# A hybrid layer on eight cores: C's broadcast in four pieces, a conversion in two, five out-projection blocks loaded steps ahead, and attention's exponential by heads

## Chip, cores and metric

One Trainium2 chip, all 8 cores. Each core runs the same program on one of 8 sequences of 2048 tokens with 1024 features, and the cores exchange nothing. The metric is the device time in microseconds (us) of the slowest core.

## What is computed

One layer on x [8, 2048, 1024], four residual blocks in a row, each on a layer norm of its input:

```
x = x + mamba(norm(x))
x = x + mlp(norm(x))
x = x + attention(norm(x))
x = x + mlp(norm(x))

mamba:   xb, zb = split(x @ in_proj_w)             # 2 x 2048 channels
         xb = silu(causal_conv4(xb) + conv_b); zb = silu(zb)
         dt, B, C = split(xb @ x_proj_w)           # 128, 16, 16
         dt = softplus(dt @ dt_proj_w + dt_proj_b)
         h  = exp(dt * A) * h + dt * B * xb        # 16 states, over time
         y  = sum(h * C, states) + xb * D
         out = (y * zb) @ out_proj_w
mlp:     w -> mean(|w|) * sign(w);  w2 @ gelu(w1 @ x + b1) + b2
attention: in each token the 16 heads attend to one another
         (the softmax is over heads: each token has 16 x 16 scores)
```

## The kernel before, in words

**Stages.** The program runs the four blocks one after another: the mamba block until about 1564 us, the first MLP until 2020, attention until 2413, the second MLP until the end. Five engines have an instruction list each, run it in order, and wait for one another by semaphores. SyncE (SP) issues nearly all DMAs, in one list of its own; GpSimd (POOL) issues those that convert float32 weights to bfloat16 in HBM.

**Mamba.** The 2048 tokens are done in four quarters of 512 (`q`), each quarter in 16 steps (`s`, 64 in all) of 128 channels, and each step in 8 pairs (`p`; `P` counts 512 pairs), a pair being two of the 16 states. A pair takes: ScalarE, two decays (line 1381); TensorE, the input products in `inp` (line 1195); VectorE, two scans of 512 (line 1531). Two pairs, a quad `J`, then take one product with C on GpSimd in `hc` (line 993), preceded by a small copy of the carry (line 988), and the sum over states on TensorE in `sum_y` (line 1219). The scan writes one of four buffers `hh`. TensorE's list at pair P is: `inp(P + 1)`, at even P `sum_y` of the quad two pairs back, then the side work of the pair.

**Side work.** `MambaPlan` deals the other work out to the pairs in a fixed order, which all engines follow: in-projection blocks (`z` and `xa`, line 1108), the convolution (`xc`, line 1122), `x_proj` (`xp`, line 1134) which yields dt, B and C, out-projection of the quarter before (`o0`, `o8`, line 1162), statistics and normalisation of the next quarter (`st`, `ap`). Weight blocks are loaded up to three items ahead: three buffers `wi` of 256 KB for the in-projection, two buffers `wo` of 512 KB for the out-projection. The work of quarter q + 1 up to `x_proj` is done in steps 4 to 14 of quarter q. `x_proj` ends in step 14 of the quarter before, at its fifth pair, and `bt` follows at the sixth (P = 117, 245, 373, kept as `bt_at`). ScalarE then copies B and C to `bcr`; in `share_c` SyncE writes C to `c_hbm`, waits for it (`m_bs`), and loads it back broadcast over 128 partitions, 2 MB, into one of two buffers `cbc`. Behind it SyncE's list has the load of block `z` 15 of the quarter (`z` 31, 47 later), a load or store of the D diagonals, block `z` 16, and, with step 16, the loads for the statistics. From `bt` on GpSimd makes the next quarter's B diagonals in four parts, one behind the `hc` of every second pair (`b_diagonals`, line 964).

**Opening.** Quarter 0's in-projection reads its 16 `xa` blocks as float32 into `stage`; GpSimd converts each (line 952) and SyncE stores the result to `ip_bf` for the later quarters (`keep_wi`, semaphores `m_ws`). A buffer `wi` can be written again only when its store has landed. Behind the conversion of block 12 GpSimd issues the DMA that converts rows 2048 to 2559 of the in-projection weights in HBM (`cast_in(4, 0, 512)`, semaphore `m_c4`); the loads of `z` blocks 0 to 3 wait for it (`load_wi`). Six more such DMAs of 256 rows follow during steps 0 to 3. Quarter 0's C is loaded by `share_c(0)`; GpSimd waits for it ahead of pair 0 (`m_cb0`).

**End of mamba.** After the last pair VectorE gates, then normalises the first half of the result for the MLP (`ap` 4 and 5, lines 1457 and 1461), while TensorE does the 8 out-projection blocks of the last quarter. The outro's list is: `ap` 4 in 8 parts, blocks 0 to 3 with their residual additions (line 1518), half of `ap` 5, block 4, the other half of `ap` 5, blocks 5 to 7. Blocks 0 and 1 are loaded in step 63; block m waits for a buffer until block m - 2 is done (`pe_out`). The first weight rows for the MLP's magnitudes (`fetch_magnitude`) are issued behind the loads of blocks 6 and 7. Then (`ld_r2`) SyncE waits for the last part of `ap` 5 and loads 2 MB of x, and behind it the MLP's further weights. The MLP's first four weight blocks are loaded and signed (line 1910) steps ahead. Its list on ScalarE is: signs of blocks 4 and 5, GELU 0 (line 1932), GELU 1, two squares for a norm (line 1700), and TensorE has the norm's matmul (line 1742) behind its first six column groups.

**Attention.** The 2048 tokens are done in 8 windows `w` of 256, each in 4 groups `g`, 32 in all; a group holds 8 tiles of 128 rows (head and token) with 128 scores each. For each group TensorE makes scores into two PSUM banks (`sc`), VectorE takes the maximum of each row over 128 scores (line 2330), subtracts it (line 2334) into `ee`, ScalarE takes the exponential of all 1024 elements (line 2257), VectorE sums (line 2342), takes the reciprocal (line 2345) and multiplies (line 2348); TensorE transposes (line 2179) and multiplies with V (line 2192). Between them stand the projections of the next window, Q, K and V in blocks (line 2131): Q blocks are copied out by ScalarE (line 2248), K and V blocks by VectorE (line 2319). `AttnPlan` fixes one order for all engines. For a group with Q and K blocks it is: scores of g + 1, 5 projections, exponential of g + 1, V tokens of g (TensorE line 2170, ScalarE's copy line 2263), 3 projections, product with V of g - 1, softmax's end of g + 1, transposes of g. Projections, V tokens, transposes, products and the output projection (line 2210) share four PSUM banks in turn; TensorE waits for the copy that frees one.

## Time and profile before

| | |
|---|---|
| time, median of 3 runs | 3024.07 us (2872.25, 3024.07, 3110.18) |
| profiled execution, its own time | 2869.88 us |
| its span, slowest core (core 4) | 2868.3 us |
| spans of the 8 cores | 2842.1 to 2868.3 us |
| granted TensorE clock, mean of a core | 0.927 to 0.934 of full |
| busy: TensorE (PE) | 2357.0 us, 82% |
| VectorE (DVE) | 1837.1 us, 64% |
| ScalarE (ACT) | 1786.0 us, 62% |
| GpSimd (POOL) | 1408.5 us, 49% |
| chain that ended last | TensorE 53%, VectorE 15%, ScalarE 13%, issue 11%, DMA 5%, GpSimd 1% |

How to read it: a busy share is an average over stages that have different limits. Times in the profile count from the first instruction of the core. The chain of waits is followed back from the last instruction, at each step to what released it. The cores agree within 1%, so core 4 stands for all of them.

### The profile page before, as it was taken

Reading aid. Unit: us, or ns where it says so; the run is one execution under the profiler, and the core shown is the slowest. Engines: PE = TensorE matmul, PEld = TensorE weight load, DVE = VectorE, ACT = ScalarE, POOL = GpSimd, SP = SyncE. Lnnn points to the kernel's source line nnn. Section 1 sums busy time; section 2 is a strip of 40 time slices with the busy share of each in tenths; the row PEclk is TensorE's granted clock in tenths of the full one; section 3 lists DMA queues with packets and bytes.
Section 4 is the critical chain, followed back from the end, with each engine's and each line's share of the span. In section 5 each row is a group of like instructions: output and inputs, shape, how many; then the busy total and the mean of one; then the engine's idle time right before and its main releaser. Section 6 shows DMA issues by size and latency. Waiting matters only on the chain.

```text
span 2868.3 us, 47945 instructions; the slowest of 8 cores (2842.1 to 2868.3 us)
## 1 busy us (share of the span) xinstructions
PE 2357.0 (82%) x16098; PEld 1128.2 (39%) x16340; DVE 1837.1 (64%) x1900; ACT 1786.0 (62%) x2520; POOL 1408.5 (49%) x737
## 2 busy tenths in 40 slices
PE   6657887688866888676666999999878887999999
PEld 2223332233322333232222444444656653444444
DVE  3479997899979999899996554330467673300000
ACT  3467996688866888677871753753343435744643
POOL 2368998699986999888882100200280144100000
PEclk8878998899988999898888999999999998999999
DMA  7644534553344444341116676233101112222234
GB/s 198 154 109 91 110 77 113 127 124 88 70 110 127 119 106 92 91 120 45 60 39 196 201 235 198 71 115 90 45 9 46 28 50 81 73 78 77 74 96 146
DMA packets 131582, 292.35 MB, mean 102 GB/s; under 512 B 16944, under 2 KB 25584, under 8 KB 129152
## 3 DMA queue, kind: packets, MB, share of 16 engines
q1 hardware_dynamic: 127168, 254.37, 29.9%
q0 software_dynamic: 4176, 34.90, 7.6%
q8 instruction: 138, 2.26, 0.3%
q14 instruction: 100, 0.82, 0.1%
HBM read 295.74 MB, written 57.90 MB: 123 GB/s over the span
## 4 chain that ended last, share of the span: by engine, by line
PE 53%; DVE 15%; ACT 13%; issue 11%; DMA 5%; POOL 1%; SPq 0%; DVEq 0%; ACTq 0%; another core or an unknown queue 0%; POOLq 0%
PE ps L2065 15%; PE ps L2048 15%; DVE X L1531 11%; ACT AR L1381 8%; PE ps L2131 5%; PE ps L1108 4%; PE ps L1219 3%; PE ps L2210 2%; DMA AR<-ip_bf 2%; PE ps L1195 2%; ACT L1381 2%; ACT L1365 1%; PE ps L1162 1%; POOL AR L993 1%; PE ps L1122 1%
## 5 line engine op out<-in xcount | busy, mean ns | idle before, releaser
L1531 DVE TENSOR_TENSOR_SCAN X<-AR,ps 128x512 bf16<-128x512 f32 x1024 | 1201.1, 1245 | 79.5 <-PE ps L1195 53.9
L993 POOL TENSOR_TENSOR AR<-X 128x2048 bf16<-128x2048 bf16 x256 | 1040.4, 4064 | 48.4 <-DVE X L1531 48.4
L1381 ACT ACTIVATE AR<-AR 128x512 f32<-128x512 f32 x1024 | 652.3, 711 | 34.8 <-DVE X L1531 34.0
L1195 PE MATMUL ps<-AR 64*128 64x128 bf16 x4096 | 218.0, 230 | 286.9 <-DVE X L1531 271.2
L2048 PE MATMUL ps<-AR 128*128 128x512 bf16 x2008 | 444.0, 379 | 3.9 <-DVE X L1518 1.3
L2065 PE MATMUL ps<-AR 128*128 128x512 bf16 x2007 | 440.4, 379 | 2.1
L2010 DVE TENSOR_TENSOR X<-AR,X 128x512 f32<-128x512 f32 x64 | 43.5, 692 | 471.9 <-ACT AR L1950 471.9
L1910 ACT ACTIVATE AR<-AR 128x1024 bf16<-128x1024 bf16 x256 | 258.4, 1047 | 128.3 <-DMA AR<-w1c 73.5
L1108 PE MATMUL ps<-X,AR 128*128 128x512 bf16 x1001 | 270.5, 415 | 54.0 <-DMA AR<-ip_bf 23.5
L1195 PEld LDWEIGHTS ps<-AR 64*128 64x128 bf16 x4096 | 131.7, 99 | 459.7 <-issue 458.8
L1219 PE MATMUL ps<-AR 128*128 128x512 bf16 x961 | 291.4, 426 | 18.3 <-issue 10.2
L2048 PEld LDWEIGHTS ps<-AR 128*128 128x128 bf16 x2048 | 200.1, 98 | 245.0 <-issue 5.5
L2065 PEld LDWEIGHTS ps<-AR 128*128 128x128 bf16 x2048 | 200.3, 98 | 241.7 <-issue 0.5
L1659 POOL TENSOR_TENSOR AR<-X 128x512 f32<-128x512 f32 x10 | 12.6, 1264 | 568.2 <-DVE X L2010 334.8
L1932 ACT ACTIVATE AR<-ps,AR 128x1024 bf16<-128x1024 f32 x128 | 153.8, 1203 | 115.0 <-PE ps L2048 108.1
L2131 PE MATMUL ps<-AR 128*128 128x256 bf16 x1536 | 188.3, 283 | 21.7 <-DVE AR L2319 9.7
L1950 ACT ACTIVATE AR<-ps,AR 128x512 f32<-128x512 f32 x64 | 46.3, 773 | 225.4 <-PE ps L2065 216.8
L1108 PEld LDWEIGHTS ps<-X,AR 128*128 128x128 bf16 x1024 | 102.9, 105 | 198.0 <-issue 106.3
L2131 PEld LDWEIGHTS ps<-AR 128*128 128x128 bf16 x1536 | 152.2, 101 | 49.7 <-issue 25.9
L1219 PEld LDWEIGHTS ps<-AR 128*128 128x128 bf16 x1024 | 91.3, 105 | 129.0 <-issue 54.8
L1372 ACT ACTIVATE AR<-ps 128x512 bf16<-128x512 bf16 x64 | 38.2, 597 | 149.2 <-PE ps L1179 149.2
L1162 PE MATMUL ps<-AR 128*128 128x512 bf16 x496 | 119.5, 385 | 9.9 <-DMA AR<-op_bf 7.4
(143 smaller groups left out, 2452.2 us busy)
## 6 DMA issues: line engine op xcount, KB each, us to landing
AR<-w1c SPq DMA_DIRECT2D x128, 256.0 KB, 2.7
AR<-w SPq DMA_DIRECT2D x64, 512.0 KB, 4.7
AR<-w2c SPq DMA_DIRECT2D x128, 256.0 KB, 3.4
AR<-ip_bf SPq DMA_DIRECT2D x112, 256.0 KB, 4.1
AR<-x_fm SPq DMA_DIRECT2D x80, 256.0 KB, 5.5
AR<-op_bf SPq DMA_DIRECT2D x32, 512.0 KB, 5.6
AR<-cdg SPq DMA_DIRECT2D x48, 256.0 KB, 3.3
X<-ip_pk SPq DMA_DIRECT2D x16, 512.0 KB, 5.9
```

Source lines behind the costliest of these rows:

```text
L993: gp.e.tensor_tensor(out=flat(C.hc[J % 2]).rearrange("p (k e) -> p k e", k=2), in0=C.hh[J % 4], in1=C.cbc[q % 2][:, 2 * j:2 * j + 2, :], o ...
L1108: f = pe.e.matmul(b, C.wi[n % 3][:, k, :], C.xn[q % 2][k], start=(k == 0), stop=(k == 7))
L1162: f = pe.e.matmul(b, C.wo[n % 2][:, k, :], C.yz[(16 * q + k) % NYZ], start=(k == 0), stop=(k == 15))
L1195: f = pe.e.matmul(C.bank(2 * (P % 2) + h)[:, tb * 128:tb * 128 + 128], C.vT[s % 2][64 * h:64 * h + 64, tb * 128:tb * 128 + 128], C.dg[q % ...
L1219: f = pe.e.matmul(C.py, C.ident[:], C.hc[J % 2][:, n, :], start=False, stop=(j == 3 and n == 3))
L1381: act.e.activation(out=C.dec[P % 4][:, n, :], in_=C.dtt[s % 2], func=AF.Exp, scale=C.av[:, c, 2 * p + n:2 * p + n + 1]).then_inc(S["act_ex ...
L1531: f = ve.e.tensor_tensor_scan(out=C.hh[J % 4][:, P % 2, n * TQ:(n + 1) * TQ], data0=C.dec[P % 4][:, n, :], data1=b[:, :, n], initial=0.0 i ...
L1910: act.e.sign(out=w, in_=w).then_inc(S["act_sign"], 1)
L1932: act.e.activation(out=C.hact[:, m, :], in_=C.pair(2 * ((40 * (hx % 2) + m) % 3)), func=AF.Gelu, scale=C.al1_t[:, m:m + 1], bias=C.b1_t[:, ...
L2048: i = pe.e.matmul(pairs[m][:, ch * 512:ch * 512 + 512], C.wu[n % NW][:, k, :], xn[ch][:, k, :], start=(k == 0), stop=(k == 7))
L2065: i = pe.e.matmul(b[:, ch * 512:ch * 512 + 512], C.wu[n % NW][:, k, :], C.hact[:, kk, ch * 512:ch * 512 + 512], start=(kk == 0), stop=(kk ...
L2131: f = pe.e.matmul(b[:, 0:256], C.wts[i][:, j, k * 128:k * 128 + 128], C.xu(w)[:, k, :], start=(k == 0), stop=(k == 7))
```

## The change

Four edits are made together.

- *C's broadcast.* `share_c` is cut into `write_c` (the store to `c_hbm` and the wait for it) and four loads of 512 KB, each for one quad's states. For quarter 0 all four are issued where the one was. For the other quarters the first is issued there, and the others at the end of the next three pairs after `bt` in SyncE's list. GpSimd waits for all four (64 for 16).
- *The conversion.* Behind block 12 only rows 2048 to 2175 are converted (`m_c4`, enough for `z` block 0); rows 2176 to 2559 (`m_c4b`) follow at GpSimd's pair 1.
- *The out-projection of the last quarter.* Blocks 2 to 6 get buffers of their own, in `xbs` tiles 4 to 19 and `yz` tiles 0 to 3, and are loaded at steps 54, 56, 58, 62 and 55. Block 7 uses a `wo` buffer. Both first magnitude rows are issued behind block 7's load.
- *Attention's exponential.* VectorE's maximum is written negated, into one of two tiles `mx`. The subtraction is gone. ScalarE does eight activations of 2 x 64 elements per group, straight from PSUM, each with its column of `mx` as the bias. TensorE's scores wait for the exponential of two groups before (`act_ee`) and not for the subtraction.

```
@@ Chip @@
+        self.wo_late = [v.rearrange("p a (b c) -> p (a b) c", c=128)
+                        for v in [xbs[:, 4 * j:4 * j + 4, :]
+                                  for j in range(1, 5)] + [yz[:, 0:4, :]]]
...
-        self.mx = al([128, 8], F32)
+        self.mx = [al([128, 8], F32) for _ in range(2)]
@@ module @@
+LATE_WO = {54: 2, 55: 6, 56: 3, 58: 4, 62: 5}
+def wo_ring(q, m):
+    if q < NQ - 1 or m < 2:
+        return 8 * q + m
+    return 8 * q + 2 if m == 7 else None
@@ sp_mamba @@
-                n = 8 * q + m
+                n = wo_ring(q, m)
+                if n is None:
+                    continue
...
-                if q == NQ - 1 and m >= 6:
-                    fetch_magnitude(sp, C, m - 6)
+                if q == NQ - 1 and m == 7:
+                    fetch_magnitude(sp, C, 0)
+                    fetch_magnitude(sp, C, 1)
...
             elif kind == "xp" and it[2] == 1 and it[4] == 16:
-                share_c(it[1])
+                write_c(it[1])
+                for r in range(4 if it[1] == 0 else 1):
+                    share_c(it[1], r)
...
-            sp.wait_ge(f"m_c{m // 4}", 16 if m < 20 else 32)
+            sp.wait_ge("m_c4" if m == 16 else "m_c4b" if m < 20
+                       else f"m_c{m // 4}", 16 if m < 20 else 32)
...
+    def share_c(q, r):
         sp.dma(f"m_cb{q % 2}",
-               C.cbc[q % 2].rearrange("p k (s t) -> p k s t", s=2),
-               rows.rearrange("(k s) t -> k s t", s=2).unsqueeze(0)
-               .broadcast_to([128, 8, 2, TQ]))
+               C.cbc[q % 2][:, 2 * r:2 * r + 2, :]
+               .rearrange("p k (s t) -> p k s t", s=2),
+               c_rows(q).rearrange("(k s) t -> k s t", s=2)
+               [2 * r:2 * r + 2].unsqueeze(0)
+               .broadcast_to([128, 2, 2, TQ]))
+    def late_wo(m):
+        if m < 6:
+            sp.wait_ge("pe_dd", 48 + 4 * (m - 2))
+            sp.wait_ge("gp_v", 48 + 4 * (m - 2))
+        else:
+            sp.wait_ge("pe_out", 8 * (NQ - 1))
+        sp.dma("m_wo2", flat(C.wo_late[m - 2]),
+               d["op_bf"][m * 128:(m + 1) * 128, :])
...
         if p == 0:
             diagonal_d(s)
+            if s in LATE_WO:
+                late_wo(LATE_WO[s])
...
         for i in range(3):
             side(M.side[P, i])
+        for n in range(1, NQ):
+            if 0 < P - M.bt_at[n] < 4:
+                share_c(n, P - M.bt_at[n])
@@ gp_mamba @@
                 if n == 12:
-                    cast_in(4, 0, 512)
+                    cast_in("4", 4 * 512, 128)
...
-        if p in (1, 5) and 1 <= i < 7:
+        if P == 1:
+            cast_in("4b", 4 * 512 + 128, 384)
+        elif p in (1, 5) and 1 <= i < 7:
...
-        gp.wait_ge(f"m_cb{q % 2}", 16 * (q // 2 + 1))
+        gp.wait_ge(f"m_cb{q % 2}", 64 * (q // 2 + 1))
@@ pe_mamba: out_proj @@
+        if n is None:
+            w = C.wo_late[m - 2]
+            pe.wait_ge("m_wo2", 80)
...
@@ pe_attn: scores @@
-        pe.wait_ge("ve_ee", g - 1)
+        pe.wait_ge("act_ee", g - 1)
@@ act_attn @@
     def exponent(g):
-        act.wait_ge("ve_ee", g + 1)
-        act.e.activation(out=C.ee, in_=C.ee,
-                         func=AF.Exp).then_inc(S["act_ee"], 1)
+        s = g % 2
+        ps = C.pair(2 * s).rearrange("p (r t k) -> p t r k", r=2, t=8)
+        ee = C.ee.rearrange("p t (r k) -> p t r k", r=2)
+        act.wait_ge("ve_mx", g + 1)
+        act.wait_ge("ve_aa", g)
+        for t in range(8):
+            f = act.e.activation(out=ee[:, t], in_=ps[:, t], func=AF.Exp,
+                                 bias=C.mx[s][:, t:t + 1])
+        f.then_inc(S["act_ee"], 1)
@@ ve_attn: maxima @@
         ve.wait_ge("pe_sc", g + 1)
-        ve.e.tensor_reduce(out=C.mx, in_=ps, axis=AX.XY,
-                           op=ALU.max).then_inc(S["ve_mx"], 1)
-        ve.wait_ge("ve_mx", g + 1)
-        ve.wait_ge("ve_aa", g)
-        ve.e.tensor_tensor(
-            out=C.ee.rearrange("p t (r k) -> p t r k", r=2), in0=ps,
-            in1=C.mx.unsqueeze(2).unsqueeze(3)
-            .broadcast_to([128, 8, 2, 64]),
-            op=ALU.subtract).then_inc(S["ve_ee"], 1)
+        ve.wait_ge("act_ee", g - 1)
+        ve.e.tensor_reduce(out=C.mx[s], in_=ps, axis=AX.XY, op=ALU.max,
+                           negate=True).then_inc(S["ve_mx"], 1)
```

## Rows read from the trace of the kernel before

**Rows 1.** Windows of core 4: start:end, length, busy us by engine (count), PE clock, DMA, GB/s.
```profile
2020.00:2413.00 393.00, 323.62 (x4002) 232.37 (x4010) 253.39 (x333) 156.91 (x240) 143.31 (x92) 0.93 0.14 42
```

**Rows 2.** Chain that ended last, in order of time: start, length, what.
```profile
80.88 14.79 DMA ip_bf<-AR
...
439.71 10.68 DMA AR<-ip_bf
...
1154.31 9.79 DMA AR<-ip_bf
```

**Rows 3.** Timeline 76 to 116 us: start, length, instruction [idle before, releaser].
```profile
95.78 1.04 POOL L952 CAST AR<-X 128x1024 bf16<-128x1024 f32 x1 [12.11 <-DMA ip_bf<-AR]
...
96.97 3.57 PE L1108 MATMUL ps<-X,AR 128*128 128x512 bf16 x8 [6.64 <-POOL AR L952]
...
102.58 1.89 PE L1108 MATMUL ps<-X,AR 128*128 128x512 bf16 x8
```

**Rows 4.** Waits of VectorE at the three quarter boundaries (440:475, 790:830, 1150:1180): total, times, longest.
```profile
DVE X L1531 <- PE ps L1195: 7.0, 1, 7.0
...
DVE X L1531 <- PE ps L1195: 9.2, 1, 9.2
...
DVE X L1531 <- PE ps L1195: 7.7, 1, 7.7
```

**Rows 5.** Timeline 430 to 480 us, around the first boundary.
```profile
437.61 3.77 ACT L1381 ACTIVATE AR<-AR 128x512 f32<-128x512 f32 x6
...
459.75 0.19 POOL L988 CAST AR<-X 128x4 f32<-128x4 bf16 x1 [2.64 <-DVE X L1531]
...
476.04 4.79 DVE L1531 TENSOR_TENSOR_SCAN X<-AR,ps 128x512 bf16<-128x512 f32 x4 [2.32 <-POOL AR L993]
```

**Rows 6.** Waits of TensorE from 1524 to 1600 us: total, times, longest.
```profile
PE ps L1162 <- DMA AR<-op_bf: 7.4, 5, 2.1
```

**Rows 7.** Timeline 1530 to 1590 us: last out-projection and the MLP's start.
```profile
1539.38 7.07 PE L1162 MATMUL ps<-AR 128*128 128x512 bf16 x31 [2.10 <-DMA AR<-op_bf]
...
1555.73 0.38 SPq L86 DMA_DIRECT2D X<-x  x1
...
1571.89 1.06 ACT L1910 ACTIVATE AR<-AR 128x1024 bf16<-128x1024 bf16 x1 [2.21 <-DMA AR<-w1c]
...
1577.22 0.89 PE L1742 MATMUL ps<-AR 128*128 128x512 bf16 x2 [2.94 <-ACT AR L1700]
```

**Rows 8.** Groups by line, 2020 to 2413 us: count, busy, mean ns, idle before.
```profile
L2334 DVE TENSOR_TENSOR AR<-ps,AR 128x1024 f32<-128x1024 f32 x32 | 39.2, 1225 | 5.8 <-DVE AR L2330 5.7
...
L2257 ACT ACTIVATE AR<-AR 128x1024 f32<-128x1024 f32 x32 | 33.7, 1054 | 71.4 <-DVE AR L2334 71.4
...
L2248 ACT ACTIVATE AR<-ps,AR 128x256 bf16<-128x256 f32 x64 | 29.9, 473 | 57.0 <-PE ps L2131 56.8
```

**Rows 9.** The page's groups by line, whole kernel.
```profile
L1381 ACT ACTIVATE AR<-AR 128x512 f32<-128x512 f32 x1024 | 652.3, 711 | 34.8 <-DVE X L1531 34.0
...
L1365 ACT ACTIVATE AR<-ps,AR 128x512 f32<-128x512 f32 x64 | 43.9, 687 | 0.8
...
L964 POOL TENSOR_TENSOR AR<-AR 128x1024 bf16<-128x1024 bf16 x12 | 22.8, 1897 | 0.0
```

**Rows 10.** Waits of TensorE in attention, 2020 to 2413 us: total, times, longest.
```profile
PE ps L2170 <- DVE AR L2319: 16.9, 11, 4.5
PE ps L2131 <- DVE AR L2319: 9.7, 6, 2.4
```

**Rows 11.** Timeline of one group of attention, from 2319 us.
```profile
2319.16 0.47 ACT L2248 ACTIVATE AR<-ps,AR 128x256 bf16<-128x256 f32 x1 [1.27 <-PE ps L2131]
...
2319.86 0.44 PE L2170 MATMUL ps<-AR 64*64 64x64 bf16 x16 [0.80 <-DVE AR L2319]
...
2320.48 0.58 ACT L2263 ACTIVATE AR<-ps 128x512 bf16<-128x512 bf16 x1
...
2322.95 0.42 PE L2192 MATMUL ps<-AR 128*64 128x128 bf16 x8
```

More of the change, by code:

```diff
@@ L40 @@
     *(f"m_al{i}" for i in range(4)),
-    "m_wi0", "m_wi1", "m_wi2", "m_wo0", "m_wo1", "m_cd0", "m_cd1",
+    "m_wi0", "m_wi1", "m_wi2", "m_wo0", "m_wo1", "m_wo2", "m_c4b", "m_cd0", "m_cd1",
     "m_dd0", "m_dd1", "f_o",
@@ L65 @@
     "ve_al1", "ve_al2", "act_sign", "pe_w1", "act_gelu", "pe_w2", "act_w2", "ve_x",
-    "act_bq", "pe_qkv", "act_q", "ve_k", "ve_v", "pe_sc", "ve_mx", "ve_ee",
+    "act_bq", "pe_qkv", "act_q", "ve_k", "ve_v", "pe_sc", "ve_mx",
     "act_ee", "ve_sm", "ve_aa", "pe_vtok", "act_vtok", "pe_at", "act_at",
@@ L233, in mamba_buffers @@
         self.hi = self.cwh.rearrange("p c (h j) -> p c h j", h=2)
-        self.yz = [al([128, TQ], BF16) for _ in range(NYZ)]
-        self.xbs = [al([128, TQ], BF16) for _ in range(NXB)]
+        yz = al([128, NYZ, TQ], BF16)
+        xbs = al([128, NXB, TQ], BF16)
+        self.yz = [yz[:, i, :] for i in range(NYZ)]
+        self.xbs = [xbs[:, i, :] for i in range(NXB)]
+        self.wo_late = [v.rearrange("p a (b c) -> p (a b) c", c=128)
+                        for v in [xbs[:, 4 * j:4 * j + 4, :]
+                                  for j in range(1, 5)] + [yz[:, 0:4, :]]]
         self.wi = [al([128, 8, 128], BF16) for _ in range(3)]
@@ L912, in diagonal_d, with c_rows, write_c @@
             sp.dma(f"m_dd{i}", flat(C.ddg[i]), rows)
-    def share_c(q):
-        rows = d["c_hbm"][(q % 2) * 16:(q % 2) * 16 + 16, :]
+    def c_rows(q):
+        return d["c_hbm"][(q % 2) * 16:(q % 2) * 16 + 16, :]
+    def write_c(q):
         sp.wait_ge("act_bcr", q + 1)
-        sp.dma("m_bs", rows, C.bcr[16:32, :])
+        sp.dma("m_bs", c_rows(q), C.bcr[16:32, :])
         sp.wait_ge("m_bs", 16 * (q + 1))
         sp.wait_ge("gp_hc", 64 * (q - 1))
+    def share_c(q, r):
         sp.dma(f"m_cb{q % 2}",
-               C.cbc[q % 2].rearrange("p k (s t) -> p k s t", s=2),
-               rows.rearrange("(k s) t -> k s t", s=2).unsqueeze(0)
-               .broadcast_to([128, 8, 2, TQ]))
+               C.cbc[q % 2][:, 2 * r:2 * r + 2, :]
[11 more added lines that the diff above has]
+               d["op_bf"][m * 128:(m + 1) * 128, :])
     sp.dma("m_cpk", C.cpk, d["cpk"])
@@ L996, in hc, with cast_in @@
             op=ALU.mult).then_inc(S["gp_hc"], 1)
-    def cast_in(b, r, n):
-        gp.dma(f"m_c{b}", d["ip_bf"][b * 512 + r:b * 512 + r + n, :],
-               d["ip_pk"][b * 512 + r:b * 512 + r + n, :])
+    def cast_in(name, r, n):
+        gp.dma(f"m_c{name}", d["ip_bf"][r:r + n, :], d["ip_pk"][r:r + n, :])
     def cast_out(m):
@@ L1019, in gp_mamba @@
     side(M.intro)
-    gp.wait_ge("m_cb0", 16)
+    gp.wait_ge("m_cb0", 64)
     gp.dma("m_mask", d["onehc"], d["oneh"])
@@ L1025, in gp_mamba @@
         i = 2 * s + (p == 5)
-        if p in (1, 5) and 1 <= i < 7:
-            cast_in(5 + (i - 1) // 2, (i - 1) % 2 * 256, 256)
+        if P == 1:
+            cast_in("4b", 4 * 512 + 128, 384)
+        elif p in (1, 5) and 1 <= i < 7:
+            cast_in(5 + (i - 1) // 2, 2304 + 256 * i, 256)
         elif p in (1, 5) and 7 <= i < 14:
@@ L1152, in out_proj @@
     def out_proj(kind, q, m):
-        n = 8 * q + m
+        n = wo_ring(q, m)
         name = ("o", q, m)
-        pe.wait_ge(f"m_wo{n % 2}", 16 * (n // 2 + 1))
+        if n is None:
+            w = C.wo_late[m - 2]
+            pe.wait_ge("m_wo2", 80)
+        else:
+            w = C.wo[n % 2]
+            pe.wait_ge(f"m_wo{n % 2}", 16 * (n // 2 + 1))
         pe.wait_ge("ve_yz", 16 * q + 16)
@@ L1161, in out_proj @@
         for k in range(lo, lo + 8):
-            f = pe.e.matmul(b, C.wo[n % 2][:, k, :],
+            f = pe.e.matmul(b, w[:, k, :],
                             C.yz[(16 * q + k) % NYZ], start=(k == 0),
```

## The prediction

> **What bounds the kernel now.** I read the stretches of the span first, then the chain of waits in order of time, then each engine's waits in the stretches that the change touches, and last the timelines there. The scan part lasts until about 1524 us. In it VectorE's scans set the pace, and GpSimd's products with C follow close behind. Both MLPs are TensorE at full clock, and nothing in the change touches them except the start of the first. Attention lasts 393 us, of which TensorE is busy 324, VectorE 253 and ScalarE 157 [rows 1]. The chain shows where a DMA holds everything: 14.8 us in the opening, and one load of an in-projection block of about 10 us at each of the three boundaries between quarters (first and last shown) [rows 2].
>
> **Part 1, the conversion in two (opening).** GpSimd converts weight block 14 only when the store that frees its buffer has landed. That store is in flight together with the 512-row conversion issued beside it. GpSimd sits idle 12.1 us for it, and TensorE 6.6 us behind GpSimd. TensorE's next eight matmuls then take 3.57 us, where the same eight take 1.89 us a little later [rows 3]. So the stall is worth at most 6.6 + 1.7 = 8.3 us. A quarter of the conversion stays. If the wait shrinks with the bytes, a quarter of GpSimd's 12.1 us, 3.0, is left, less than the 12.1 - 6.6 = 5.5 us that TensorE has in hand. Against that, other stores of the same kind are waited for too, so I leave 1.5 us and take **7 us**, between 3 and 8. The other 384 rows are issued by GpSimd at its second pair, behind one small product and ahead of its first large one. They are wanted by the load of block 17, and the queue of SyncE, which waits there, has only loads behind it that come when step 1 starts, some seven pairs later. I cost that at nothing; if this cover fails, the statistics of quarter 1 start late by what the conversion overruns.
>
> **Part 2, C in four pieces.** At each boundary SyncE issues 2 MB for C and right behind it the 256 KB block that TensorE wants next. TensorE stands in the in-projection, the products that feed the scan stand behind it in its queue, and VectorE is idle 7.0, 9.2 and 7.7 us, together 23.9 [rows 4]. Now only 512 KB are ahead. The wait's chain piece was 10.7 us for 2.25 MB [rows 2]; by bytes, 0.75 MB take 3.6, and with 1.5 us of it taken as fixed, 4.6. At the first boundary the block then lands 6.1 us earlier, and with the 1.7 us of slow matmuls that the idling costs [rows 3] this covers the 7.0. At the last it lands 9.8 - 4.6 = 5.2 us earlier, with the 1.7 again 6.9, so of the 7.7 about 1 us stays. SyncE issues pieces 1 and 2 directly behind that block and piece 3 behind the next, since none of them waits; they delay the block after it, which is wanted a step (about 19 us) later, and the loads of the statistics.
>
> What is late next is GpSimd. At a boundary it makes four B diagonals of 1.9 us each [rows 9], 7.6 us more than usual. In the stall it caught up: through the first one it idles only 2.64 us, and at 476 us VectorE waits 2.32 us for it [rows 5]. GpSimd may lag by about one group of four scans (4.79 us [rows 5]) before TensorE's sum, and behind it the scans, wait. So the first boundary can give at most 2.6 + 4.8 = 7.4 us, which just holds the 7.0, with no room for jitter. I take off 1.5 to 2 us at each boundary for this lag and the last 1 us: 23.9 - 3 x 1.6 - 1 = **18 us**. Bounds: 8 (the lag is not recovered) and 24. In quarter 0 the four pieces are issued one behind another and GpSimd waits for all; three more issues cost SyncE under half a microsecond each, in a wait that covers them: nothing, at most 2 us.
>
> **Part 3, five out-projection blocks early.** TensorE's waits for these blocks come to 7.4 us in five waits [rows 6], and all go. The loads sit in steps 54 to 62, on buffers last used steps before, and their waits are already met when SyncE comes to them. But this is not the gain. The MLP's first GELU stands in ScalarE's queue behind the sign of the sixth weight block, whose load lands at 1571.9 us [rows 7]. It was issued behind the 2 MB of x at 1555.7 us, and SyncE issues that after VectorE's last normalisation. Only the first two of the five waits, at most 2.1 us each, lie ahead of that half of the normalisation [rows 7]; so the 2 MB start about 2.4 us earlier, while TensorE arrives 7.4 us earlier. TensorE waits 2.94 us at 1577 us now [rows 7]; it would then wait about 8, and a wait as long leaves it at the lower clock for its next matmuls, as the 1.7 us of [rows 3] show. 2.4 - 1.7 is **1 us**; bounds -2 and 7.4.
>
> **Part 4, the exponential by heads.** VectorE loses 32 subtractions of 1.225 us, and the wait of about 0.17 us for its maximum ahead of each (5.7 us in all) [rows 8]: 1.4 us per group. ScalarE gets eight activations of 128 elements in place of one of 1.054 us. No such row exists. From PSUM with a bias, 256 elements take 473 ns [rows 8] and 512 take 687 [rows 9], so 0.84 ns an element and a fixed 259 ns: 366 ns for one. Back to back, six of 711 ns [rows 9] fill 3.77 us [rows 5], so each overlaps the next by 0.1 us. Eight take 8 x 0.27 + 0.1 = 2.2 us, 1.2 more than before. Bounds: 1.4 (overlap of 0.2) and 3.0 (no overlap). The Trainium skill, "ScalarE: Activation LUTs", section on the cost of a table load, gives 280 ns plus 0.833 ns an element with a pointer bias and an overlap of 93 ns. The trace agrees with it to 0.02 us per activation; by the page the eight take 2.4 us, and the sum below would lose 2 to 3 us.
>
> Where it pays: TensorE waits 16.9 + 9.7 = 26.6 us, 17 times, for VectorE's K and V outputs, which stand behind that subtraction [rows 10]. Each wait can give back up to 1.4 us, at most 23.8; some are shorter (0.80 [rows 11]), so 19 to 20. Where it costs: in groups with Q blocks ScalarE starts the exponential after its third Q output, ending at 2319.6 us in the group shown, not after the subtraction, so all of the longer duration is late. The V-token copy follows it at 2320.5, and TensorE's product with V wants that copy [rows 11]. The copy would end at about 2322.4, and TensorE, 0.8 us ahead of now, would ask for it at 2322.15: some 0.3 us are lost, in 11 or so such waits 4 us. Fewer long waits give some clock back, and the groups without projections, where VectorE, ScalarE and TensorE follow one another, get a little; 4 us. Together **20 us**; bounds 4 and 28.
>
> **Sum.** 7 + 18 + 1 + 20 = 46 us, against the profiled execution's own 2869.9 us: **2824 us**. That execution is the lowest kind of the three runs shown (2872); their median of 3024 us stands 5% above it with no row that explains it, so the forecast is for an execution like the profiled one.
>
> **Rivals.** (a) *Everything at its upper bound:* 8 + 24 + 7 + 28 = 67, 2803 us. For it: lower-clock stretches vanish with the waits. Against: GpSimd's room of 7.4 us. (b) *The exponential's pieces eat the gain:* at 3.0 us for eight, each of the 11 Q waits loses what it got and others begin; attention gives 4, the total is 30, 2840 us. For it: ScalarE's queue carries the copies that TensorE waits for. (c) *Every piece pays a fixed part of its own:* the 1.5 us taken above is paid by each transfer in turn, not beside the others. Two pieces then hold the wanted block, or the loads behind it, 3 us longer at each of three boundaries, and GpSimd waits 4.5 us longer for C before its first product: 13.5 us, so a gain of 33 and 2837 us. Against it: the block's 10.7 us from issue to landing hold nearly all of C's transfer as well, so the two transfers' fixed parts already overlap [rows 2]. The Trainium skill, "DMA: Bandwidth & Descriptors", section Bandwidth, has a rule against this change: batch transfers to 1 MiB or more; with the fixed part of about 2 us per transfer that the page gives, (c) would be 18 us and not 13.5. (d) *Slower than before:* a single small activation costs as much as one of 512 elements, 711 ns. Then eight take 5.7 us, the exponential ends 5.7 - 1.05 - 1.4 = 3.2 us later, and all but about 0.7 of it is waited for in each of 32 groups: 80 us against 26 elsewhere, 2924 us. It decides from about 0.5 us per piece on, where attention loses what the rest gains. (e) *The parts do not do what they say,* the block is wanted later anyway and another load takes its place: within 10 us of before.
>
> **Numbers.** The forecast 0.58 (own range 2808 to 2843), (a) 0.16, (b) 0.10, (c) 0.09, (d) 0.03, (e) 0.04. Two per cent, about what a measurement of this kernel can tell from no change, is 57 us: 2812 and 2927. Faster by more: (a), and 0.06 of the forecast, 0.22. Slower by more: half of (d) and mishaps, 0.02. Within: 0.76. The range that leaves out no more than 2 in 10 goes from 2800 to 2856.
>
> **What would show it.** Right: no wait over 2 us for an in-projection block at the three boundaries; new waits of VectorE or TensorE for GpSimd's products there; GpSimd's wait at block 14 under 5 us; no wait for out-projection blocks, and a longer wait of TensorE, 6 to 9 us, some 12 us into the MLP; eight activations in 2.1 to 2.5 us; attention 373 us long, with TensorE's waits for the K and V outputs under 10 us and more waits for ScalarE. Wrong: attention as long as before, boundaries with the block still 8 us under way, or a first MLP that starts and ends 7 us earlier.

## The result and the profile after

| | before | changed |
|---|---|---|
| median of 6 runs each | 2872.28 us | 2914.17 us (2829.70 to 3102.04) |
| profiled execution, its own time | 2869.88 us | 2829.70 us |
| span, slowest core | 2868.3 us (core 4) | 2828.2 us (core 1) |
| spans of the 8 cores | 2842.1 to 2868.3 | 2810.1 to 2828.2 |
| median of the 8 ends | 2851.6 | 2819.1 |

The ratio of changed to before is **0.9873, interval 0.9852 to 0.9895**, a gain of 36.5 us on 2869.9. Both medians hold executions that the chip slowed down, which the ratio leaves out, and so they are not to be compared. 46 us were forecast. The profiled execution stands at 2829.7 us, 6 us above the forecast of 2824 and inside its range. The change is 1.3% faster, which is clear of the interval and less than the two per cent of which the prediction speaks.

The page after: the chain's shares, and groups by line (busy, mean ns, idle before).

```profile
PE 54%; ACT 15%; DVE 15%; issue 10%; DMA 3%; POOL 2%; SPq 0%; DVEq 0%; ACTq 0%; POOLq 0%
...
L1269 PE MATMUL ps<-AR 128*128 128x512 bf16 x1024 | 307.7, 429 | 14.7 <-POOL AR L1037 14.7
```

The DMA share of the chain went from 5% to 3%, GpSimd's from 1% to 2%. TensorE's sums over states waited 14.7 us for GpSimd's products, on the slowest core before 7.5.

The stages tell more than the page. In the table every number is a median over the eight cores of one profiled execution, read from the start times of a stage's first instructions. "Boundaries" is the time of steps 14 and 15, 30 and 31, 46 and 47 together. "Scans" runs from step 14 to the start of the last scan, "turn" from there to the 64th matmul of the first MLP. (Medians of stages don't add up to the median of the ends.) Lines of the scan part stand 44 to 50 lower than before, in the experiments up to 5 away from that: 1153 is the in-projection, 1245 the input products, 1269 the sum over states, 1581 the scan, 1037 GpSimd's product, 1008 its B diagonals.

| us | first scan | boundaries | scans | turn | attention | ratio to before |
|---|---|---|---|---|---|---|
| before | 123.0 | 134.2 | 1080.6 | 64.2 | 389.5 | 1 |
| changed | 115.3 | 126.8 | 1075.5 | 62.1 | 372.3 | 0.9873 |
| C in one | 115.3 | 134.7 | 1079.0 | 61.9 | 369.1 | 0.9899 |
| block first | 115.0 | 122.3 | 1075.5 | 61.9 | 372.0 | 0.9855 |
| diagonals spread | 114.9 | 122.4 | 1071.9 | 62.1 | 371.7 | 0.9866 |
| block first and spread | 115.4 | 120.6 | 1068.7 | 62.5 | 371.2 | 0.9852 |
| block first, C in one | 114.8 | 122.1 | 1070.3 | 62.0 | 372.3 | 0.9881 |
| block first, few diagonals | 114.9 | 119.8 | 1065.3 | 62.9 | 371.7 | 0.9847 |
| w1 early | 116.4 | 127.0 | 1073.8 | 54.8 | 372.1 | 0.9834 |
| one exponential | 115.0 | 127.2 | 1072.1 | 62.1 | 363.0 | 0.9849 |
| V tokens first | 116.2 | 126.5 | 1073.8 | 62.1 | 369.8 | 0.9881 |
| one conversion | 124.8 | 126.1 | 1073.8 | 62.0 | 366.1 | 0.9901 |

So the parts brought 7.7 us (opening), 7.4 at the boundaries of which 5.1 were left at the last scan, 2.1 at the turn and 17.1 in attention. The forecast had 7, 18, 1 and 20. Beside the median core stands the slowest one, core 4 before and core 1 after: by it the same four are 3.0, 15.6 (first scan to last), 4.3 and 19.9 us. Core 4 alone doesn't stand for the others at the boundaries, close as the spans are.

### The profile page after: what moved, and what is told of

Same layout as the page of the kernel before. It is cut to its first block, busy times and chain, and to the rows that moved or that the text cites. A ratio compares the mean times of both kernels' runs of the same rounds, so it can differ in the third digit from the quotient of the medians.

```text
span 2828.2 us, 48355 instructions; the slowest of 8 cores (2810.1 to 2828.2 us)
## 1 busy us (share of the span) xinstructions
PE 2389.2 (84%) x16340; PEld 1127.4 (40%) x16340; DVE 1800.9 (64%) x1868; ACT 1819.5 (64%) x2744; POOL 1411.6 (50%) x738
## 4 chain that ended last, share of the span: by engine, by line
PE 54%; ACT 15%; DVE 15%; issue 10%; DMA 3%; POOL 2%; SPq 0%; DVEq 0%; ACTq 0%; POOLq 0%
PE ps L2098 15%; PE ps L2115 15%; DVE X L1581 11%; ACT AR L1431 8%; PE ps L2181 5%; PE ps L1153 4%; PE ps L1269 3%; PE ps L1245 2%; PE ps L2260 2%; ACT L1431 2%; PE ps L1138 1%; ACT L1415 1%; PE ps L1212 1%; DVE AR L1591 1%; PE ps L1167 1%
## 5 line engine op out<-in xcount | busy, mean ns | idle before, releaser
L1581 DVE TENSOR_TENSOR_SCAN X<-AR,ps 128x512 bf16<-128x512 f32 x1024 | 1201.5, 1245 | 66.4 <-PE ps L1245 34.5
L2098 PE MATMUL ps<-AR 128*128 128x512 bf16 x2048 | 448.1, 380 | 1.3 <-DVE X L1568 1.3
L2115 PE MATMUL ps<-AR 128*128 128x512 bf16 x2048 | 443.0, 379 | 1.5 <-ACT AR L1960 1.5
L1269 PE MATMUL ps<-AR 128*128 128x512 bf16 x1024 | 307.7, 429 | 14.7 <-POOL AR L1037 14.7
L1167 PE MATMUL ps<-AR 128*128 128x512 bf16 x512 | 122.8, 383 | 1.4 <-DVE AR L1568 1.4
```

The lines of the kernel that those rows point to most:

```text
L1167: f = pe.e.matmul(b, C.cd[i][:, w, :], C.xbp[i][:, t:t + TQ], start=(w == 0), stop=(w == 7))
L1269: f = pe.e.matmul(C.py, C.ident[:], C.hc[J % 2][:, n, :], start=False, stop=(j == 3 and n == 3))
L1581: f = ve.e.tensor_tensor_scan(out=C.hh[J % 4][:, P % 2, n * TQ:(n + 1) * TQ], data0=C.dec[P % 4][:, n, :], data1=b[:, :, n], initial=0.0 i ...
L2098: i = pe.e.matmul(pairs[m][:, ch * 512:ch * 512 + 512], C.wu[n % NW][:, k, :], xn[ch][:, k, :], start=(k == 0), stop=(k == 7))
L2115: i = pe.e.matmul(b[:, ch * 512:ch * 512 + 512], C.wu[n % NW][:, k, :], C.hact[:, kk, ch * 512:ch * 512 + 512], start=(kk == 0), stop=(kk ...
```

## The experiments

Each runs against the kernel before on the same chip. The question was where part 2's 18 us had gone, then what parts 1, 3 and 4 were made of.

**C in one** (part 2 undone; `share_c` loads all 2 MB in one DMA).

```
-                for r in range(4 if it[1] == 0 else 1):
-                    share_c(it[1], r)
+                share_c(it[1], 0)
...
-            if 0 < P - M.bt_at[n] < 4:
-                share_c(n, P - M.bt_at[n])
```

> The changed kernel with C's broadcast again as one transfer of 2 MB in every quarter; the other three parts stay. Theory G (GpSimd is what comes next): part 2 is worth only 5 to 6 us in all, because the four B diagonals put GpSimd some 4 to 7 us behind as soon as the block is no longer late. Steps 14 to 16 take together 8 us more at the three boundaries (median core), the quarters between them 3 us less, the ratio to the kernel before is about 0.989 against 0.987 for the changed kernel. Theory Q (as forecast: part 2 is worth 18 us, the rest of the missing time lies in another part): the three boundaries take 15 us or more longer in sum, ratio 0.993 or above.

Measured: the boundaries take 7.9 us more, the scans from step 14 on 3.5 us more, ratio 0.9899 (0.9880 to 0.9918). Part 2 is worth 3.5 to 5 us in the median core, not 18. Theory Q falls. Theory G has the ratio; its 8 us for steps 14 to 16 at the three boundaries came out as 5. Core 1 stands out here with 142.3 us at its boundaries where the others have 130.1 to 136.3, as core 4 did before with 141.8 against a median of 134.2. The long stalls of [rows 4] were those of one core of eight.

In the changed kernel the cores split. VectorE, TensorE and GpSimd waits around boundary 3 (1109 to 1185 us), first on core 2, where the block is late, then on core 4, where it is not: total, times, longest.

```profile
DVE X L1581 <- PE ps L1245: 6.4, 2, 6.1
...
PE ps L1153 <- DMA AR<-ip_bf: 4.9, 1, 4.9
...
PE ps L1269 <- POOL AR L1037: 2.3, 3, 1.4
```

```profile
PE ps L1269 <- POOL AR L1037: 7.9, 4, 3.0
DVE X L1581 <- PE ps L1245: 5.4, 4, 3.2
...
PE ps L1153 <- DMA AR<-ip_bf: 0.3, 1, 0.3
```

VectorE loses 5 to 6 us either way; only the releaser behind TensorE has changed. The timeline of core 4 there shows how: start, length, instruction, idle before.

```profile
1142.12 1.90 POOL L1008 TENSOR_TENSOR AR<-AR 128x1024 bf16<-128x1024 bf16 x1
...
1144.11 4.05 POOL L1037 TENSOR_TENSOR AR<-X 128x2048 bf16<-128x2048 bf16 x1
...
1148.13 1.89 POOL L1008 TENSOR_TENSOR AR<-AR 128x1024 bf16<-128x1024 bf16 x1
...
1148.69 1.49 PE L1269 MATMUL ps<-AR 128*128 128x512 bf16 x3 [2.97 <-POOL AR L1037]
...
1154.12 1.88 POOL L1008 TENSOR_TENSOR AR<-AR 128x1024 bf16<-128x1024 bf16 x1
...
1154.30 1.86 PE L1269 MATMUL ps<-AR 128*128 128x512 bf16 x4 [2.50 <-POOL AR L1037]
```

GpSimd has no gap between a product and a diagonal. Its round of 4.05 + 1.89 us is longer than VectorE's four scans of 4.79, and the sum over states, with the input products behind it in TensorE's queue, waits for the rest.

The block itself is still slow to land. The chain of core 1 at boundary 1: start, length, what.

```profile
433.01 1.45 DMA c_hbm<-AR
...
434.53 0.37 SPq L86
...
434.99 7.50 DMA AR<-ip_bf
...
442.73 3.57 PE ps L1153 x8
```

It takes 7.5 us from issue to landing with 512 KB ahead and 1 MB issued right behind, where 4.6 was forecast. That is one of the slower landings: over the eight cores and three boundaries it takes 4.6 to 8.4 us, median 5.9 (before: 7.4 to 12.6, median 9.1). The block is issued at 435 us only because SyncE's list has the store of C and the wait for ScalarE ahead of it.

**Block first.** The store of C and its pieces move behind the load.

```
-                write_c(it[1])
-                for r in range(4 if it[1] == 0 else 1):
-                    share_c(it[1], r)
+                if it[1] == 0:
+                    write_c(0)
+                    for r in range(4):
+                        share_c(0, r)
...
-            if 0 < P - M.bt_at[n] < 4:
-                share_c(n, P - M.bt_at[n])
+            if P == M.bt_at[n]:
+                write_c(n)
+            if 0 <= P - M.bt_at[n] < 4:
+                share_c(n, P - M.bt_at[n])
```

> The changed kernel, but at the three boundaries the store of C, the wait for it and the four pieces stand behind the load of the in-projection block that TensorE wants next (z 15, 31, 47) in SyncE's list; that load can then go some 13 us earlier (its buffer is free at about 421 us at the first boundary, it is issued at 435 us now). All theories: TensorE's waits for that block, 0.3 to 4.9 us a core and boundary now, fall to zero. Theory G (GpSimd bounds the boundary then): TensorE's waits for GpSimd's products of 4 to 8 us per boundary take their place on every core, and the three boundaries change by less than 4 us in sum. Rival D (what is left at the boundary is the block's landing, 7.5 us after its issue on core 1): each boundary gives back its wait and the slow matmuls behind it, 2.5 + 1.7 us, so 10 to 12 us in sum.

SyncE's DMAs of core 4 at boundary 1: the block now goes right behind the one ahead of it (x2), 13.6 us before the store of C.

```profile
415.24 0.86 SPq L86 DMA_DIRECT2D AR<-ip_bf  x2
428.88 0.32 SPq L86 DMA_DIRECT2D c_hbm<-AR  x1
430.36 1.39 SPq L86 DMA_DIRECT2D X<-c_hbm  x3
```

No core waits for the block any more at any boundary; at boundary 1 it lands 2.9 to 3.3 us after its issue. Core 4's waits at boundary 3, as above:

```profile
PE ps L1272 <- POOL AR L1040: 7.9, 4, 3.0
DVE X L1584 <- PE ps L1248: 5.4, 4, 3.2
```

Every core now looks like core 4 did: TensorE waits 4.3 to 8.1 us for GpSimd's products in the three steps from 14, 30 and 46 on. The boundaries take another 4.5 us less (theory G had less than 4, rival D 10 to 12), but steps 32 and 48 behind them take 26.6 and 23.1 us in place of 25.4 and 22.9, and the scans end at 1075.5 us as they did without the edit. Rival D falls: removing the wait in full gains nothing that shows at the last scan.

**Diagonals spread.**

```
-                r = (P - M.bt_at[n] - 1) // 2
+                r = {2: 0, 6: 1, 10: 2, 12: 3}.get(P - M.bt_at[n])
```

> The changed kernel, with GpSimd's four B diagonals of a boundary behind its products at pairs 2, 6, 10 and 12 after the transposition of B instead of 2, 4, 6 and 8; SyncE's list is untouched. Theory G: TensorE's waits for GpSimd's products (6 to 8 us on the cores where the block comes in time) fall to under 3 us; the boundaries gain up to 5 us each on those cores and little on those where the block is late, 3 to 8 us in sum at the median core. Rival D: no change at the boundaries beyond 2 us in sum, since the block's landing decides.

The boundaries take 4.4 us less and the scans 3.6. Six cores stand at 120.9 to 124.1 us for the boundaries, core 3, where the block was late at all three (2.2, 3.6 and 3.9 us), at 130.8. So rival D falls in the median core and holds on core 3.

**Both together.**

> Both edits of the two kernels ahead of this one: the wanted block is issued ahead of the store of C, and GpSimd's B diagonals are spread over pairs 2, 6, 10 and 12. Theory G (two limits one behind the other, and either alone hides the other): only both together give the boundary back, 4 to 6 us each, 12 to 18 us in sum, which is what part 2 was forecast to bring and did not; the ratio to the kernel before is 0.981 to 0.983. Rival D: the same as with the block first alone, 10 to 12 us. Third possibility: another work of the boundary (the ScalarE decays, which VectorE waits 3.3 to 3.9 us for in these stretches now) sets it, and neither edit gives more than 3 us.

Boundaries of 120.6 to 121.0 us on all cores. Six steps hold 48 pairs of two scans of 1.245 us, 119.5 us: 1 us is left. The waits for GpSimd and behind it on core 4 at boundary 3 are

```profile
PE ps L1272 <- POOL AR L1040: 4.3, 4, 1.4
DVE X L1584 <- PE ps L1248: 3.8, 2, 3.1
```

The scans gain 6.8 us on the changed kernel, and the ratio is 0.9852 (0.9832 to 0.9872). Theory G as written, that only both edits together give the boundary back, 12 to 18 us and a ratio of 0.981 to 0.983, is not borne out. Alone they gave 4.5 and 4.4 us at the boundaries, together 6.2, so either alone gave most of it. There was no more to get: a median core had 134.2 - 119.5 = 14.7 us to give in the kernel before, of which 126.8 - 119.5 = 7.3 were left in the changed one.

**Few diagonals, block first.** GpSimd's diagonals of quarters 2 and 3 have 128 columns in place of 1024.

```
+        e = 8 if q == 1 else 1
...
-            .broadcast_to([128, 8, 64, 2]),
+            .broadcast_to([128, e, 64, 2]),
```

> The kernel with the wanted block ahead of the store of C, and GpSimd's B diagonals of quarters 2 and 3 cut to an eighth of their columns (the other columns keep the values of two quarters before); those of quarter 1 are made in full. So the first boundary is the control for the other two. Theory G (GpSimd's 7.6 us of diagonals are what the boundaries give back): at boundaries 2 and 3 no wait for GpSimd's products over 1 us, steps 31 and 47 stay at 20 to 20.5 us, and steps 32 and 48 fall from 26.6 and 23.1 us by the lag, 2 to 4 us each, to about 23.5 and 20; boundary 1 stays at 20.6 and 26.3 us. Rival W (the steps behind the boundary are long because TensorE has the statistics and the normalisation there): steps 32 and 48 change by less than 1 us.

Boundary 1, the control, stays: steps 15 and 16 take 20.6 and 26.3 us. Steps 31 and 47 take 19.3 us each, steps 32 and 48 24.7 and 20.0, in place of 26.6 and 23.1. Core 4's waits around boundary 3:

```profile
POOL AR L1041 <- DVE X L1585: 2.6, 3, 1.0
PEld ps L1233 <- issue: 2.5, 4, 0.8
POOL AR L1036 <- DVE X L1585: 2.4, 3, 1.4
```

Now GpSimd waits for VectorE, and the rows of TensorE for GpSimd and of VectorE for TensorE are gone. This shows that the diagonals are the second limit: the scans end 10.2 us earlier than with the block first alone. Rival W falls for steps 32 and 48.

**Block first, C in one.**

> The changed kernel, with the wanted block ahead of the store of C and C's broadcast as one transfer of 2 MB again. Theory O (what counts is that the block is not behind the transfer in SyncE's list, not the transfer's size): TensorE waits nowhere for an in-projection block, the boundaries take what they take with four pieces (steps 15, 31, 47 at 20.6 to 20.9 us, steps 16, 32, 48 at 26.3, 26.6 and 23.1), within 2 us in all. Rival P (pieces matter for the loads behind as well): the next block (z 16, 32, 48) or the loads of the statistics come late, and the steps behind the boundary take 2 us or more longer each.

The boundaries take 122.1 us against 122.3 with four pieces, the scans 1070.3 against 1075.5; ratio 0.9881 (0.9854 to 0.9908). Steps 32 and 48 are 27.0 and 24.1 us, 0.4 and 1.0 longer, and no core waits for a block at a boundary. Theory O holds at the boundaries: the four pieces did in part what a changed order does in full. The 5.2 us between the scans are not explained; they are of the size of the steps described in the last section. Here the Trainium skill's rule of batching to 1 MiB or more ("DMA: Bandwidth & Descriptors", section Bandwidth) neither helps nor hurts: 2 MB in one and in four stand within 0.2 us of each other at the boundaries.

**One conversion** (part 1 undone).

```
-                    cast_in("4", 4 * 512, 128)
+                    cast_in("4", 4 * 512, 512)
```

> The changed kernel, with the 512 rows converted in one DMA behind block 12 again. Theory (as forecast): the opening is longer by what part 1 was worth, 7 us; the first scan starts at 122 to 123 us and not at 115.3, and GpSimd waits about 12 us for the store of block 11. Rival: the opening gained by something else (the first quarter's C in four pieces lands sooner), and the first scan stays within 2 us of 115.

The first scan starts at 124.8 us, 9.5 later. The rival falls, also because "C in one" left the first scan at 115.3 us. GpSimd and TensorE of core 1 in the opening, at block 14, with all 512 rows converted beside it:

```profile
97.21 1.04 POOL L996 CAST AR<-X 128x1024 bf16<-128x1024 f32 x1 [11.05 <-DMA ip_bf<-AR]
```

```profile
98.40 3.57 PE L1151 MATMUL ps<-X,AR 128*128 128x512 bf16 x8 [7.09 <-POOL AR L996]
```

and in the changed kernel:

```profile
94.35 1.04 POOL L996 CAST AR<-X 128x1024 bf16<-128x1024 f32 x1 [6.88 <-DMA ip_bf<-AR]
...
95.54 1.89 PE L1153 MATMUL ps<-X,AR 128*128 128x512 bf16 x8 [1.43 <-POOL AR L996]
```

These are [rows 3] once with the stall and once without. The eight matmuls behind the long wait take 3.57 us, behind the short one 1.89.

**w1 early.** Weight blocks 4, 5 and 6 of the MLP ahead of the 2 MB of x (and no longer in the MLP's own list).

```
                     fetch_magnitude(sp, C, 1)
+                    for a in range(3):
+                        fetch_block(sp, C, AHEAD + a)
```

> The changed kernel, with the MLP's weight blocks 4, 5 and 6 loaded behind the last out-projection block's load and the first magnitude rows, ahead of the 2 MB of x and not behind them (their buffers lie where the B diagonals did, free when the scans end). Theory X (as forecast: the early out-projection blocks gained 5 us up to the MLP's start and lost nearly 4 again, because GELU 0 waits for blocks 4 and 5 behind the 2 MB): TensorE's wait of 6 to 9 us some 12 us into the MLP falls below 1 us, its first 64 column groups take 16 to 17 us and not 22.8, all later stages as before, 6 to 8 us in all, ratio about 0.985. Rival Y (the squares wait for the 2 MB of x themselves, or the magnitude rows): the wait stays above 4 us and the gain below 3 us.

In the changed kernel core 1 shows the wait that the forecast named, 6 to 9 us some 12 us into the MLP (over the cores 5.8 to 9.0 us): the 2 MB issued, the MLP's first columns, GELU's sign of block 4, and TensorE's wait for the squares.

```profile
1534.46 0.38 SPq L86 DMA_DIRECT2D X<-x  x1
...
1536.89 10.52 PE L2098 MATMUL ps<-AR 128*128 128x512 bf16 x48 [1.33 <-DVE X L1568]
...
1545.80 1.06 ACT L1960 ACTIVATE AR<-AR 128x1024 bf16<-128x1024 bf16 x1 [51.03 <-DMA AR<-w1c]
```

```profile
1553.36 1.10 PE L1792 MATMUL ps<-AR 128*128 128x512 bf16 x2 [5.95 <-ACT AR L1750]
```

With the three blocks first, core 1:

```profile
1522.06 2.74 SPq L86 DMA_DIRECT2D AR<-w1c  x3
...
1535.37 0.37 SPq L86 DMA_DIRECT2D X<-x  x1
```

```profile
1549.26 0.89 PE L1794 MATMUL ps<-AR 128*128 128x512 bf16 x2 [0.94 <-ACT AR L1752]
```

The wait falls to 0.94 us, the turn from 62.1 to 54.8 us. Ratio **0.9834 (0.9821 to 0.9847)**: faster than both kernels, with an interval that does not touch the changed kernel's. Theory X holds, rival Y falls: the squares waited for the weight blocks' signs ahead of them.

**One exponential.** All rows of a group take the first head's maximum.

```
-        for t in range(8):
-            f = act.e.activation(out=ee[:, t], in_=ps[:, t], func=AF.Exp,
-                                 bias=C.mx[s][:, t:t + 1])
+        f = act.e.activation(out=ee, in_=ps, func=AF.Exp,
+                             bias=C.mx[s][:, 0:1])
```

> The changed kernel, with the exponential of a group as one activation of 1024 elements from PSUM, all rows of a group with the first head's maximum as bias (the other heads' maxima are left out); VectorE's subtraction stays away. It measures what the eight pieces cost on the critical path, 8 in 2.17 us against one of about 1.05. Theory A (as forecast: about 4 us, a third of a microsecond in each of 11 groups with Q blocks, and a little in the groups without projections): attention takes 367 to 369 us and not 372. Rival B (the pieces lie beside other work): within 1 us of 372.

ScalarE's group in the changed kernel's attention and in this one, core 1 each (count, busy, mean ns):

```profile
L2313 ACT ACTIVATE AR<-ps,AR 128x128 f32<-128x128 f32 x256 | 69.4, 385 | 44.6 <-DVE AR L2388 44.6
```

```profile
L2312 ACT ACTIVATE AR<-ps,AR 128x1024 f32<-128x1024 f32 x32 | 35.6, 1113 | 44.9 <-DVE AR L2387 44.9
```

Attention takes 363.0 us, 9.3 less. Rival B falls, and theory A's size was too small by half. The 366.1 us of "one conversion" are no measure for it, since that execution lacks a wait that both kernels compared here have (last section). Cores with the same time at the lower clock there take 372.2 to 372.9 us in the changed kernel and 362.7 to 366.7, median 363.0, in this one: the pieces cost 9 us. Whether they are lost in the groups with Q blocks, as theory A has it, is not shown.

**V tokens first.** The copy of the V tokens ahead of the exponential.

```
+            self.put("vtok", g)
             if g + 1 < NG:
                 self.put("ex", g + 1)
-            self.put("vtok", g)
```

> The changed kernel, with ScalarE's copy of the V tokens ahead of the eight exponential pieces in each group, not behind. TensorE waits 9.2 us for ScalarE's copy of the transposes and 3.4 us for that of the V tokens in attention (both medians over the cores). Theory A (the copy stands behind 1.1 us more of exponential, and that is lost): the waits for the V tokens' copy vanish, attention takes 1 to 3 us less. Rival B (the exponential is what the softmax's end and the transposes wait for): it ends 0.65 us later in up to 32 groups, attention takes up to 10 us more.

Attention took 369.8 us. Kernels with attention unchanged gave 366.1 to 372.3, so nothing can be said of a gain; rival B's loss of up to 10 us is excluded. The time, 0.9881 (0.9868 to 0.9894), is no better.

**Three and four edits together**: diagonals spread, w1 early, V tokens first; and block first as well.

> The changed kernel with three of the edits tried alone: GpSimd's B diagonals at pairs 2, 6, 10 and 12, the MLP's weight blocks 4 to 6 loaded ahead of the 2 MB of x, the copy of the V tokens ahead of the exponential. If they add up: 5 us at the boundaries and the steps behind them, 7.3 us at the MLP's start, 0 to 2.5 us in attention, 12 to 15 us under the changed kernel, ratio about 0.982. If the copy's move is worth nothing (its attention of 369.8 us lies among the 369 to 372 of kernels with the same attention): 10 to 12 us and 0.983.

> The same, with the wanted in-projection block ahead of the store of C as well. Theory G: with the diagonals spread, GpSimd's lag is what is left, and the block's wait lies beside it, so this is within 3 us of the kernel without it. Rival: on the cores where the block still comes late (steps 15, 31 and 47 up to 3 us longer there) it gives 2 us a boundary, 4 to 6 us in all on the slowest core.

| us | boundaries | scans | turn | attention | slowest core | ratio |
|---|---|---|---|---|---|---|
| three | 124.1 | 1070.4 | 54.8 | 372.2 | 2814.2 | 0.9847 (0.9779 to 0.9916) |
| four | 120.6 | 1065.3 | 54.8 | 371.0 | 2815.3 | 0.9852 (0.9823 to 0.9882) |

The median of the eight ends is 2807.5 and 2806.5 us, 11.6 and 12.6 under the changed kernel's 2819.1, and the spans are the shortest of all profiled executions here (2818.2 for few diagonals, 2820.3 for w1 early). The expectation for the three was 12 to 15 us, or 10 to 12 if the copy's move is worth nothing. The ratios don't confirm it; their intervals are wide and take in w1 early's and the changed kernel's. The attention of 372.2 us shows no gain from moving the V tokens' copy. With the block first the boundaries and scans are shorter by 3.5 and 5.1 us, but the slowest core is not: theory G's "within 3 us" holds by the span alone.

## Why the forecast came out as it did

- **Part 1, the opening: right in size, wrong in one detail.** 7.7 us against 7; undoing it costs 9.5. GpSimd's wait at block 14 was to fall under 5 us and is 3.2 to 6.9 over the cores. The wait doesn't shrink in proportion to the bytes, but the 5.5 us in hand cover most of it, so TensorE waits at most 1.9 us for that block on any core.
- **Part 2, the boundaries: the step that failed, mis-sized.** 18 us forecast; 5.1 measured in the median core, 3.5 by the experiment that undoes it, both below the lower bound of 8. Three terms were off. The 23.9 us of stalls of [rows 4] are those of the slowest core: in the other seven the same stalls come to 13.9 to 21.0 us, and the median of all eight is 16.4. The block lands 5.9 us after its issue in the median, and up to 8.4, not 4.6; so at 10 of 24 boundaries (eight cores, three each) TensorE still waits over 2 us for it, up to 4.9, where the prediction named no wait over 2 us as the sign of being right. That the pieces issued right behind it slow it is a guess: they stand behind it on every core, also where it lands in 4.6 us. And the lag of GpSimd, named as what is late next and put at 1.5 to 2 us a boundary, costs TensorE up to 7.9 us around a boundary. "Few diagonals" shows that this term is GpSimd's extra work. That the pieces behind the block delay nothing else held.
- Core 4's boundaries went from 141.8 to 125.3 us, 16.5 less and near the forecast, but that is luck of the choice: core 4 had the longest stalls of the execution before, and in "C in one" it is core 1 that has them.
- **Part 3: right in mechanism.** No wait for an out-projection block is left. The 2 MB of x are issued 36.9 us after the last scan on every core, in place of 39.5 on core 4 (2.6 earlier against 2.4 forecast) and of 38.7 in the median. The turn is 2.1 us shorter against 1; no experiment undid this part, and the cores before lie 9 us apart in the turn, so the size is not shown closer. The 7.4 us of waits of [rows 6] were again those of the slowest cores; four had 2.3 to 3.0. "w1 early" shows that the rest, 7.3 us, lay behind that transfer.
- **Part 4: near in size by luck, with terms off that offset each other.** The window of attention of core 1, as [rows 1]:

```profile
1998.00:2371.00 373.00, 319.76 (x4011) 229.59 (x4009) 217.17 (x301) 190.63 (x464) 144.70 (x92) 0.94 0.15 44
```

  VectorE is busy 36.2 us less than in [rows 1], ScalarE 33.7 more, TensorE the same within 4 us. The gain is 17.1 us (19.9 between the slowest cores) against 20; attention 372.3 us long against 373. Eight pieces take 2.17 us against 2.2. TensorE's waits for the K and V outputs fell from 26.6 us [rows 10] to 7.2, as forecast. But the pieces cost 9 us and not 4 and, with attention at 363 us without them, taking the subtraction off VectorE was worth 26 and not 24. And one wait is new, which the forecast did not have: TensorE now comes to a matmul of the next layer norm before GpSimd has the sum for it. The line is from core 1, 97 us into attention:

```profile
2094.78 2.05 PE L1799 MATMUL ps<-AR 128*128 128x512 f32 x2 [4.14 <-POOL AR L1713]
```

  The kernel before has no wait there. In the stretch around it, from the seventh to the twelfth group, attention takes 60.2 us in place of 54.9, and outside it some 21 us less than before (medians). By the Trainium skill, "ScalarE: Activation LUTs", section "What ACT_TABLE_LOAD costs", the eight pieces would take an estimated 2.4 us; the measurement decides for 2.17.
- **Rivals.** (b) had the right engine, ScalarE, and the pieces do cost 9 us, but eight take 2.17 us and not 3.0, and attention still gave 17 us and not 4. (c) is not seen: pieces and one transfer are alike once the block is out of the way. (d) is excluded by the 385 ns of a piece. (a) failed at GpSimd, as said.

The misses of the median core, 13 us short in the scans and 3 in attention against 1 over at the opening and 1 at the turn, come to 14 us, more than the 9.5 between 46 and 36.5: the slowest core, which the metric takes, gained more than the median one. So the total came nearer than its parts, and that is luck.

## What to carry to other kernels

Ahead of splitting a large transfer, look at what stands in front of the wanted load in its queue: moving one store and its wait behind a load whose buffer was free removed the whole wait on all cores, with the transfer in one piece or in four. (Here that alone showed no gain at the last scan, because the next engine was late too.) When a stall goes, compute the round of the next engine (here 4.05 + 1.89 us against 4.79) over the whole stretch in which it has extra work, because it had been catching up in the stall. And read a stall on all cores: the slowest core of one execution is slow by its own stalls, and another takes its place.

## What was not expected of the hardware

- **Attention with the same instruction lists takes different times, and one stretch decides it.** In nine kernels with one attention (72 cores) it took 365.3 to 373.4 us. The stretch lies between the seventh and the twelfth group. The 35 cores that spend 17.1 us of it at TensorE's lower clock (1.2 GHz) took 372.0 to 373.4 us for all of attention, the 37 that spend 13.7 us or less there 365.3 to 371.3. Two cores of the changed kernel and one of "one conversion", the same 60 us of attention in each: start:end, length, busy us by engine (count), PE clock, DMA, GB/s.

```profile
2080.00:2140.00 60.00, 48.85 (x616) 36.77 (x616) 33.45 (x44) 30.10 (x75) 44.28 (x25) 0.86 0.06 14
```

```profile
2068.00:2128.00 60.00, 50.42 (x660) 38.98 (x660) 35.24 (x50) 31.50 (x81) 44.92 (x25) 0.89 0.11 27
```

```profile
2074.00:2134.00 60.00, 51.80 (x735) 40.82 (x734) 38.22 (x56) 35.63 (x88) 42.74 (x24) 0.97 0.11 28
```

  They took 372.9, 368.5 and 365.8 us. In the changed kernel every core waits 4.1 us for GpSimd's sum here, and on core 1 the granted clock is 0.53 in the 10 us that begin as the wait ends. In "one conversion" seven of eight cores don't wait, and core 1 goes through the same matmul at full clock:

```profile
2087.46 1.02 PE L1797 MATMUL ps<-AR 128*128 128x512 f32 x2
```

  Why GpSimd is in time there was not found. Before an effect of under 8 us in attention is read from one execution, this stretch has to be compared.
- **The scans' length comes in steps.** From step 14 to the last scan the cores of all fourteen kernels took between 1058.0 and 1092.6 us, nearly always within 0.3 us of a value such as 1065.3, 1068.7, 1072.1, 1075.5 or 1078.9, some 3.4 us apart. What makes the steps was not found; in the changed kernel cores 0 and 3 took the same 1068.6 us with 211 and 191 us at the lower clock. A difference of 3.5 us between two medians there, as that for part 2, may be one such step; the boundaries, 7.9 us in the same pair, are the firmer number.
